# The first weight loaded in four column blocks from two queues, with three matmuls on ones ahead

**Profile.** How to read it: one execution, slowest core, us unless ns; L and a number is a source line. 1 busy time by engine, 2 the same in 40 slices (tenths; PEclk the granted TensorE clock), 3 DMA queues, 4 the chain that set the end, 5 groups by cost and what they waited for, 6 DMA issues and landing times.

```text
span 836.4 us, 12617 instructions
## 1 busy us (share of the span) xinstructions
PE 817.1 (98%) x3972; PEld 676.1 (81%) x3972; DVE 614.1 (73%) x1684; ACT 391.4 (47%) x699; POOL 252.0 (30%) x290
## 2 busy tenths in 40 slices
PE   8999999999999999999999999999999999999974
PEld 8888888888888888888888888888888888888852
DVE  5836868687777858777785867878586777958466
ACT  4735463554445355444536445353644535364242
POOL 1001151523424151342316134331513333151124
PEclk9999999999999999999999999999999999999986
DMA  8101003020200202020020202002020201101002
GB/s 277 52 0 51 1 1 101 1 101 0 87 14 6 94 0 100 0 100 0 16 84 0 100 0 100 0 26 74 0 100 0 100 0 48 52 0 51 1 0 102
DMA packets 22323, 38.53 MB, mean 46 GB/s; under 512 B 2464, under 2 KB 4768, under 8 KB 22304
## 3 DMA queue, kind: packets, MB, share of 16 engines
q1 hardware_dynamic: 22304, 38.28, 13.3%
HBM read 21.50 MB, written 16.78 MB: 46 GB/s over the span
## 4 chain that ended last, share of the span: by engine, by line
PE 95%; DVE 3%; ACT 1%; issue 1%; POOL 0%; DVEq 0%; POOLq 0%
PE ring L253 38%; PE gram L253 21%; PE ring L329 9%; PE gram L329 5%; PE gram L331 4%; PE ring L331 4%; PE gram L357 3%; PE gram L309 2%; PE gram L386 2%; PE rows L364 2%; PE gram L285 1%; PE ring L309 1%; DVE st L711 1%; PE rows L482 0%; PE ring L274 0%
## 5 line engine op out<-in xcount | busy, mean ns | idle before, releaser
L562 ACT ACTIVATE q_sb<-gram 128x512 f32<-128x512 f32 x64 | 38.0, 594 | 161.3 <-PE gram L253 161.3
L253 PE MATMUL ring<-w_vo_hi,hT_hi 128*128 128x512 f32 x256 | 105.1, 411 | 0.0
L689 DVE TENSOR_TENSOR v_lo<-ring,v_hi 128x512 fp32r<-128x512 f32 x64 | 44.2, 690 | 76.7 <-ACT v_hi L523 76.7
L253 PE MATMUL ring<-w_vo_half,hT_lo 128*128 128x512 f32 x256 | 100.5, 393 | 0.0
L253 PE MATMUL ring<-w_vo_lo,hT_hi 128*128 128x512 f32 x256 | 100.4, 392 | 0.0
L253 PE MATMUL gram<-y_hi,hT_hi 128*128 128x512 f32 x256 | 99.7, 389 | 0.0
L253 PE MATMUL gram<-y_hi,hT_lo 128*128 128x512 f32 x256 | 99.6, 389 | 0.0
L253 PE MATMUL gram<-y_lo,hT_hi 128*128 128x512 f32 x256 | 99.6, 389 | 0.0
L523 ACT ACTIVATE y_hi<-ring 128x512 fp32r<-128x512 f32 x86 | 50.9, 593 | 72.9 <-PE ring L331 62.9
L815 DVE SCALAR_TENSOR_TENSOR h1s_lo<-h,h1s_hi 128x512 fp32r<-128x512 f32 x64 | 45.5, 715 | 49.4 <-POOL h L199 49.1
L1024 POOL TENSOR_SCALAR c_ve<-mv 128x4 f32<-128x4 f32 (+1 forms) x17 | 4.5, 265 | 251.4 <-DVE mv L722 251.4
(11 more groups left out here) (177 smaller groups left out, 1934.6 us busy)
## 6 DMA issues: line engine op xcount, KB each, us to landing
x_in<-in_x SPq DMA_DIRECT2D x64, 256.0 KB, 2.9
out<-x SPq DMA_DIRECT2D x60, 256.0 KB, 2.0
kernels<-in_w_lang_t SPq DMA_DIRECT2D x2, 512.0 KB, 3.9
x<-in_w_grav_t SPq DMA_DIRECT2D x2, 512.0 KB, 7.0
x_in<-in_w_v SPq DMA_DIRECT2D x1, 1024.0 KB, 9.7
q_sb<-in_w_o_t SPq DMA_DIRECT2D x1, 1024.0 KB, 11.7
out<-x_in SPq DMA_DIRECT2D x4, 256.0 KB, 3.2
adj_raw<-in_adj SPq DMA_DIRECT2D x1, 256.0 KB, 7.6
```

The costliest lines, as they stand in the source:

```text
L253: mm = pe.matmul(dst, lhs(a, t), rhs(b, t), start=(t == 0 and (a, b) == passes[0]), stop=(t == terms - 1 and (a, b) == passes[-1]))
L562: act.activation(q_sb[:, c, :], GRAMS[c], ACT.Copy).then_inc(S["q_copied"], 1)
L689: dve.tensor_tensor(dst, src, f(hi), ALU.subtract).then_inc(S[done], 1)
```

**Timings so far.**

| what | before |
| --- | --- |
| time, median of 3 runs | 836.61 us |
| the three runs | 835.68, 836.61, 837.6 us |
| the profiled execution, its own time | 838.5 us |
| its span | 836.4 us |
| TensorE (PE) busy | 817.1 us, 98% |
| VectorE (DVE) busy | 614.1 us, 73% |
| ScalarE (ACT) busy | 391.4 us, 47% |
| GpSimd (POOL) busy | 252.0 us, 30% |
| chain that ended last | PE 95%, DVE 3%, ACT 1%, issue 1% |

**Task.**

```python
def reference(x, adj, W_lang, W_grav, W_V, W_O, gate_logit, log_sigma, bias):
    # x 32 x 256 x 512; adj 256 x 256 (0 or 1, ones on the diagonal); weights 512 x 512; all float32
    h = maximum(layernorm(x), 0)
    z_l, z_g, v = h @ W_lang.T, h @ W_grav.T, h @ W_V.T
    zn = z_l / maximum(norm(z_l), EPS)
    A_l = maximum(zn @ zn.T, 0) * not_eye
    d2 = maximum(sq + sq.T - 2 * z_g @ z_g.T, 0)          # sq: row sums of z_g * z_g
    A_g = exp(-d2 / (2 * exp(log_sigma) ** 2)) * not_eye
    K_l, K_g = (A * adj / maximum(row_sum(A * adj), EPS) for A in (A_l, A_g))
    K = sigmoid(gate_logit) * K_l + (1 - sigmoid(gate_logit)) * K_g
    x = x + (K @ v) @ W_O.T
    h = maximum(layernorm(x), 0)
    return x + adj.T @ h + bias
```

**Change tried.** W_lang is loaded in four blocks of 128 columns, each with a semaphore of its own. SyncE issues blocks 0 and 2 and ScalarE blocks 1 and 3, each at the head of its program. The group of transposes j of W_lang waits for block j alone. The loads of W_grav stay in halves on SyncE. The number of matmuls on ones falls from seven to three.

```diff
--- before.py
+++ after.py
@@ -115,7 +115,7 @@
         wn = [[y[a][:, kind] for a in range(2)] for kind in range(2)]
         wv_s, wo_s = v, h1s
 
-        names = """wait_carrier ld_x_0 ld_x_1 ld_x_2 ld_x_3 x_moved ld_adj ld_small ld_l_0 ld_l_1
+        names = """wait_carrier ld_x_0 ld_x_1 ld_x_2 ld_x_3 x_moved ld_adj ld_small ld_l_0 ld_l_1 ld_l_2 ld_l_3
             ld_g_0 ld_g_1 ld_bias ld_wv ld_wo st_out_0 st_out_1 st_out_2 st_out_3
             c_inexact mm_inexact c_ident c_ones c_mask c_adj2 c_exp c_col
             mm_wt_l mm_wt_g wn_l_hi wn_l_lo wn_g_hi wn_g_lo mm_a_l mm_a_g a_l_hi a_l_lo a_g_hi a_g_lo
@@ -170,7 +170,7 @@
             return low_banks[kind][1][:, (j - 1) * P:(2 * j - 1) * P]
 
 
-        WARM = 7
+        WARM = 3
         LAST = PAIRS - 1
         LAST_BANKS = {
             ("x1_ready", 0): (flat(gram[0][1]), ("y_lin", GP, LAST, 1)),
@@ -201,16 +201,22 @@
 
         block = ctx.enter_context(nc.Block())
 
+        by_rows = lambda w: w.rearrange("(c r) e -> r c e", r=P)
+
+        def load_first_weight(eng, blocks):
+            for j in blocks:
+                e = slice(j * P, (j + 1) * P)
+                eng.dma_start(raw[L][:, :, e], by_rows(w_lang_t)[:, :, e]).then_inc(S[f"ld_l_{j}"], 16)
+
         @block.sync
         def _(sp):
             def load(p, par, c):
                 sp.dma_start(x_in[par][:, c, :], x_pairs[p][:, c, :]).then_inc(S[f"ld_x_{c}"], 16)
 
-            by_rows = lambda w: w.rearrange("(c r) e -> r c e", r=P)
-            for kind, w in ((L, w_lang_t), (G, w_grav_t)):
-                for half in range(2):
-                    e = slice(half * N, (half + 1) * N)
-                    sp.dma_start(raw[kind][:, :, e], by_rows(w)[:, :, e]).then_inc(S[f"ld_{KIND[kind]}_{half}"], 16)
+            load_first_weight(sp, (0, 2))
+            for half in range(2):
+                e = slice(half * N, (half + 1) * N)
+                sp.dma_start(raw[G][:, :, e], by_rows(w_grav_t)[:, :, e]).then_inc(S[f"ld_g_{half}"], 16)
             for c in range(C):
                 load(0, 0, c)
             sp.dma_start(adj_raw[:], by_rows(adj)).then_inc(S["ld_adj"], 16)
@@ -267,7 +273,7 @@
                 return ring[place % 3][:]
 
             def turn_weights(kind, j):
-                pe.wait_ge(S[f"ld_{KIND[kind]}_{j // 2}"], 16)
+                pe.wait_ge(S[f"ld_l_{j}" if kind == L else f"ld_g_{j // 2}"], 16)
                 if kind == G:
                     pe.wait_ge(S["wn_l_lo"], j + 1)
                 for c in range(DC):
@@ -606,6 +612,7 @@
                     act.wait_ge(S["mm_low_" + KIND[kind]], max(j, 2))
                     round_hi(a_form[kind][0][:, j, 0:j * P], low_place(kind, j), f"a_{KIND[kind]}_low")
 
+            load_first_weight(act, (1, 3))
             turned_weights_hi(L)
             turned_weights_hi(G)
             form_hi(L, range(DC))
```

**Effect.** Change in run time: +0.18%.

| what | before | after |
| --- | --- | --- |
| time, median of 20 runs each | 837.62 us | 838.58 us |
| lowest and highest run | 835.66, 838.78 us | 837.23, 840.47 us |
| ratio to before, 95% interval | | 1.0018 (1.001 to 1.0025) |
| profiled execution, its own time | 838.5 us | 838.16 us |
| its span | 836.4 us | 836.2 us |

The change costs 0.18%, about 1.5 us (1.0 us between the medians). The median of before over 20 runs is 1.0 us above that of its first three. The two traces, one execution of each kernel, do not show the loss: the one of after is even 0.2 us shorter. The executions of before spread over 3.1 us, and the traced one, at 838.5 us, is among its slowest.

A forecast was written before the change was run, and what follows sets the result against it. The prediction took TensorE to set the pace in the first 12 us, with later work not waiting on loads. Transposes starting earlier, partly at half pace, gain 0.4 us: 836.6 - 0.4 gives 836.2 us, range 834.9 to 837.6.

The forecast's parts named there:

- The transposes start 0.4 to 1.1 us earlier: First weight's transposes: with three matmuls on ones ending near 3.4 us, the load sets a start 0.4 to 1.1 us earlier.
- the stall that was feared from it: Before the second group of transposes: ScalarE issues block 1 perhaps only behind its table load, ending at 2.1 us; short stall.
- A block of half the size lands 0.75 us earlier: Load of W_lang: halves landed 1.5 us apart, a half-size block costs 0.75 us, so block 0 lands at 3.5 to 4.2 us.
- If that moment stays: TensorE at the start: its speed-up stays near 7.8 us, so 0.8 us earlier work is worth about 0.4 us.
- the price of about half: Start of TensorE's work: work ahead of the speed-up runs at about half pace, so half of any delay is lost.
- The way to a slower kernel that the prediction named: Gap up to 0.8 us before the transposes delays the speed-up some 4 us, costing 2.0 us: 838.2 us; slower's chance 0.06.

**Why the prediction was wrong.**

**The main cause.** The four matmuls on ones that the change takes away were not idle filler: they kept TensorE at work from 1.94 us until the weight had landed. Without them its clock rises later in the course of the kernel, and more of the transposes and products of the start run at the slow pace. That the missing matmuls cost the time is shown by single changes: with three matmuls in place of seven and the load left as it was, the kernel took 1.0020 times the time before (1.001 to 1.0029), the whole of the loss of 1.0018; with the load in four blocks and seven matmuls kept, 1.0002 (0.9992 to 1.0012), no loss clear of the noise; with no matmul on ones at all, 1.0031 (1.0019 to 1.0043). In the traces TensorE turned fast near 5.4, 5.7 and 7.8 us with seven, near 7.4, 8.8 and 9.1 us with three, and near 10.5 us with none. In the traces this later rise costs 0.66 us at the start, some half of the loss of about 1.5 us; where the rest arises is not shown (see what stays open).

**"The transposes start 0.4 to 1.1 us earlier": met in the first trace, but not by its working.** They started at 4.56 us in place of 5.05, 0.5 us earlier. The prediction had block 0 landed between 3.5 and 4.2 us, and against a start at 5.1 us before, that makes 0.9 to 1.6 us earlier, not 0.4 to 1.1. The block landed at 4.52 us, later than both of its bounds, and the two slips partly cancelled. Also the three matmuls on ones ended at 3.56 us and not near 3.4, and ScalarE issued its blocks at 0.80 us, ahead of its table load, so the stall that was feared from it did not come. But the start now follows the load, and the load is not steady: its first piece landed 3.4 to 4.6 us after the issue in eight traces of six variants of the kernel. With three matmuls and the load in halves, one execution waited 1.87 us and started its transposes at 5.42 us, later than the seven matmuls would have let it.

**"A block of half the size lands 0.75 us earlier": wrong.** The prediction took the distance between the landings of two halves (1.5 us) and halved it. In the four traces with blocks the first piece landed 3.5 to 3.9 us after the issue, in the four with halves after 3.4, 3.8, 3.8 and 4.6 us. That is 0.2 us in the mean (3.7 against 3.9 us), and less than the spread. A block from ScalarE was in flight beside the first one all the while; whether that or the shorter rows ate the rest was not tried.

**"If that moment stays": the step that failed.** The prediction read from one trace that the clock rises near 7.8 us, kept that moment when four matmuls went, and came to a gain of 0.4 us. The moment belongs neither to the kernel nor to a count of matmuls: a second trace of the unchanged kernel turned fast near 5.4 us, with the same start of the work. 7.8 us was the latest of the three traces with seven, and the earliest of the three with three matmuls was 7.4 us. In the traces the second stretch of products on W_lang starts at 17.71 us in the mean with seven (17.34, 17.54, 18.24) and at 18.36 us with three (17.74, 18.38, 18.97): 0.66 us later, where 0.4 us earlier was expected. Two executions of the changed kernel whose transposes started within 0.08 us of each other differ by 1.4 us in the rise and by 0.64 us at that stretch; two of the kernel before differ by 2.4 us and by 0.90 us. So a later rise costs 0.4 to 0.5 of the delay, and the price of about half that the prediction set was judged nearly rightly: what failed is the moment, not the price.

Behind this stands a rule of the Trainium skill (TensorE: Matmul & The Clock Gate, What's actually happening): the monitor that sets the clock runs freely and "doesn't reset when your kernel starts", so the moment of the rise depends on where in its course the first matmul falls. The traces agree that it moves between executions of one kernel (5.4 and 7.8 us), by more than the half microsecond either way that the section "What you observe" of the page gives. So one pair of traces could show a gain of 0.5 us where the runs show a loss.

**The way to a slower kernel that the prediction named was the right one.** It had the gap delaying the rise by 4 us, a figure for which it gave no row, and costing 2.0 us against 0.4 won, 838.2 us, and gave slower by over 0.2% a chance of 0.06. The measured median is 838.58 us; that the two nearly meet is luck, since 1.0 us of it is the base (below). The delay was smaller: 6.3 us in the mean of the three traces with seven and 8.4 us with three, 2.1 us later. It also seems a matter of the whole work ahead of the transposes rather than of the gap alone, since with no matmul on ones, and so no gap between them and the transposes, the loss was the largest, 2.6 us. With five matmuls, which fill the gap, the kernel was at 1.0005 of before (0.999 to 1.0019), which points to a small or no loss but does not settle it.

**The size.** The predicted 836.2 us missed 838.58 us by 2.4 us. 1.0 us of it is the base: the median of before was 836.61 us over three runs and is 837.62 over twenty. The rest is the sign and size of the change: 0.4 us faster expected, 1.0 us slower between the medians. The ratio of 1.0018 stays within 0.2%, to which the prediction gave 0.86, but only because the loss is small: its direction was not foreseen, and the interval reaches 1.0025.

**What stays open.** The few traces show 0.66 us of some 1.5 us at the start, in means of three traces that spread over more than that. Of the executions of the kernel before, 26 of the 72 it was compared with took less than 837 us, and 6 of 12 more when it was run again; with three matmuls, 2 of 44. The two traced executions of the kernel before took 838.5 and 838.19 us, so neither is one of those fast ones, and what they look like was not seen. The end of the kernel varies as well: from the turning of the last pair's matrices to the end of the span it took 30.8 to 31.9 us in the eight traces, and the clock falls and rises there too. In the traces it gives no loss: 31.0 us in the mean with three matmuls, 31.5 us with seven.

The mean granted clock that is recorded for the untraced executions says more of that end. In the traces it leaves out the slow stretch at the start (the granted clock reads 1.00 there), so it should tell of the end of the kernel alone. Of 64 executions of the kernel before that have it on record, 45 have a mean of 0.990 or more, and all 23 of them that took less than 837 us are among these 45. Of the 44 with three matmuls, only 7 reach 0.990. Among the executions below 0.990, the median is 838.25 us before (19 of them) and 838.96 us with three matmuls (37): 0.7 us, about what the traces show at the start. So the rest of the loss goes along with a clock that is slow for longer at the end in more of the executions. Why fewer matmuls on ones bring that about, and how much of the loss it costs, is not shown.

**What to carry to other kernels.**

Matmuls on dummy data ahead of the first real one should reach to the moment at which the data surely lands, not to the earliest landing: here one too many would add at most 0.44 us (seven stand in the 3.11 us from 1.94 to 5.05 us), and taking four away cost 1.5 us of the whole kernel. When a clock or another state outside the kernel's control is in play, one trace of each kernel can show the opposite of the median; take two or more traces and read the spread of the runs before crediting a moment in one trace. A difference of half a microsecond in 837 needs tens of runs of both kernels, and a base of three runs can be 1 us off.

**What the hardware showed that was not expected.**

The moment at which TensorE turns fast moved by 2.4 us between two executions of the same instructions (5.4 and 7.8 us). The column of the granted clock reads 1.00 in these first microseconds, although a product of 512 columns took 0.63 us before the turn and 0.39 us behind it; near the end of the kernel the same two durations stand beside granted clocks of 0.50 (1.2 GHz) and 1.00 (2.4 GHz). The clock records of the eight traces begin only with the rise, so ahead of it the level is to be read from durations. Two windows of the kernel before show it, for PE: stretch, length, busy (count), granted clock, DMA share, GB/s. The transposes of the first take 421 ns each; the rise lies in the second:

```profile
5.05:6.00 0.95, 0.95 (x6) 1.00 1.03 330
...
7.00:8.00 1.00, 1.00 (x6) 1.00 1.09 357
```

The windows of the kernel after at its end, in the same columns:

```profile
798.00:801.00 3.00, 1.57 (x7) 1.00 0.00 0
801.00:804.00 3.00, 0.00 (x0) 0.79 0.00 0
804.00:807.00 3.00, 2.04 (x9) 0.50 0.00 0
807.00:810.00 3.00, 3.00 (x8) 0.57 0.00 0
810.00:813.00 3.00, 3.00 (x15) 1.00 0.00 0
...
819.00:822.00 3.00, 0.69 (x3) 1.00 0.03 9
822.00:825.00 3.00, 2.52 (x8) 0.71 0.47 175
825.00:828.00 3.00, 0.59 (x2) 0.50 0.17 62
828.00:831.00 3.00, 2.92 (x7) 0.50 0.55 197
```

TensorE waits 5.28 us for VectorE up to 804.85 us, and the clock falls to 0.50 in that wait; it rises near the end of the stretch of 807 to 810 us, with TensorE at work since 804.85, and falls again between 822 and 825 us, near 823.2, while TensorE is in the middle of a group of products, after waits for VectorE of which the last took 2.79 us. The last eight products, on the path, all run at the slow level (3.77 us). In the trace of the kernel with seven matmuls and blocks the clock rose once more at the seventh of them, and they took 3.42 us. But in its first slow stretch TensorE turned fast near 811.4 us and not near 809.6, and its end took 31.9 us against 31.4 us here.
